# A decoder layer on one core: a scaling moved from ScalarE to VectorE, two copies made one, and five pieces of work put elsewhere in their queues

## The chip, the cores and the metric

The kernel runs on 1 core of one Trainium2 chip. The metric is device time in microseconds, the median of several executions. Engines are named as in the profile: PE is TensorE (PEld its weight loads), DVE is VectorE, ACT is ScalarE, POOL is GpSimd and SP is SyncE, which issues all the DMAs here.

## The reference

One layer of a decoder in fp32: attention in the layer, cross attention, and a mixture of eight experts, each behind a layer norm and with a residual add. x is (8, 112, 512), the context (8, 375, 512).

```python
x = x + _L0_attn_ref(_layernorm(x), Wq, Wkv, Wo, bo)
x = x + _L0_xattn_ref(_layernorm(x), ctx_2048, ...)
x = x + _L0_ffn_ref(_layernorm(x), Wg, Wu, Wd, Wr, temperature)

# cross attention, 16 heads of 32, an image part of 257 keys and a text part of 118
q = rms_norm(linear(x, q_w, q_b), norm_q_w)
k, v = rms_norm(linear(ctx_txt, k_w, k_b), norm_k_w), linear(ctx_txt, v_w, v_b)
k_img, v_img = rms_norm(linear(ctx_img, k_img_w, k_img_b), norm_k_img_w), linear(ctx_img, v_img_w, v_img_b)
out = linear(attention(q, k, v) + attention(q, k_img, v_img), o_w, o_b)

# experts
weights = _golden_weights(x, Wr, temperature)
h = silu(x @ Wg[e]) * (x @ Wu[e])
out = sum over e of weights[e] * (h @ Wd[e])
```

With 112 tokens, a window of 64 to each side and 64 global tokens, the first attention's mask allows nothing, so every score is the same constant and its result is a mean over the tokens of a batch. The kernel computes it in that form.

## The kernel before

Each engine has a queue of its own, written out by hand in Python loops, with semaphores between them. Products in fp32 are made of three matmuls on a high and a low part of each operand (`mm3`, lines 318 to 320): ScalarE rounds to the high part (`hi`, L852), and VectorE or GpSimd subtracts for the rest (`lo`, L1234; `wv_lo`, `o_rest`, `e_rest` on GpSimd).

**Stages.** Up to about 60 us: text keys, the first layer norm and attention, and keys and values of batch 0. Up to about 100 us: keys of batch 1 and the queries of the first half. From 100 to 320 us: the attention loop of 32 steps `n` (batch `b`, group `g` of four heads), which also holds keys and values of batches 2 to 7, and, from step 24 on, the output projection, the third layer norm's transposes and the start of expert 0. After 320 us: the experts.

**PE's units and the ring.** `UNITS` (L67 to L84) is PE's order of dense units: `("k0", b)` to `("k3", b)` keys, `("v0", b)` to `("v2", b)` values, `("s", b)` the square sums of the keys (`square_sums`, L490 and L491), `("vl",)` the values of the last image keys, `("pv", n)` the weighted sum (L651), `("o", j)` the output projection of token tile `j`, `("t2", j)` the transposes of its normed tokens (L668). They take two PSUM banks (`RING`) in turns. `begin(unit)` makes PE wait until the unit two places earlier has been read out. Keys, values and `vl` are read by ScalarE, square sums by VectorE (`key_mean`, L1289), projections by VectorE's residual add (`x2_add`, L1445), `t2` by ScalarE and then VectorE (`xt_out`, `xt_rest`).

**A step `n` on PE**: `pv(n - 1)`; `turn(n, 0)` and `turn(n, 1)`, which transpose the probabilities of the first two key tiles to banks 4 and 5 (L635); `scores(n + 2)` to banks 0 to 3 (L618); then the step's first dense unit, `turn(n, 2)` to bank 4 again, and the second dense unit. From step 26 on `turn(n, 2)` comes ahead of the first unit. `STEPS` names the two units of each step.

**A step on the others.** ScalarE: the copies of the two turned tiles (`turned`, L1000, each 128x448), the key or query root, `split_o`, `xt_out`, the exponentials of four heads of step `n + 2` (`exps`, L993, two activations for a head) with the reads of dense units between them, in the tail the root of the layer norm and its scaling `x2_norm` (L1023), and splits of coming weights (`wo_split`, `split_e`). VectorE: reciprocals of the row sums of step `n + 1` (L1423), `x2_add`, `diagonal` (L1435), six maxima (L1418), the third turned tile's copy (`turned`, L1429), key scaling (L1301, L1303), and in the tail `x2_sums` and `x2_rstd`, which ends in `nmr` (L1457), the bias of ScalarE's scaling. GpSimd: squares of the keys (L1796 to L1799) and of the text (L1777 to L1780), the normalising of step `n + 1` (L1846), which needs the reciprocals, rests of operands (L1851, L1857), and at the steps of `BIAS_STEPS` a bias add on one token tile of X (`add_bias`, L1820).

In the tail step 30's VectorE work is in this order: `reciprocals(31)`, `x2_add(5)`, `diagonal(29)`, `x2_sums(5)`, `x2_rstd(5)`, `turned(30)`, `t_parts(4)`. In step 30 ScalarE does `turned`, `x2_root(5)`, `xt_out(4)`, `x2_norm(5)`, and then `split_e(0, 1, 2, C)`, on which the last two of GpSimd's `eu_lo` wait.

Of the kernel before, what the change touches and what calls it, by code (L numbers as in the profile page):

```python
# [67 lines left out]
UNITS += [(u, 0) for u in ("k0", "k1", "k2", "k3", "v0", "v1", "s", "v2")] + [("vl",)]  # L68
# [5 lines left out]
BIAS_STEPS = (2, 6, 10, 11, 14, 15, 18)  # L74
# [34 lines left out]
def decoder(nc, x, ctxT, ctx_txt, ctx_last, wkv, wo_attn, bo4, wkT, wkiT, wvT, wviT, wqT, woT, ob, cols,  # L109
            wg, wu, wd, wr, out):  # L110
    with ExitStack() as ctx:
# [36 lines left out]
        nmr = at("nmr", 4928, [P, NT])  # L148
# [17 lines left out]
        pt = [at(f"pt{i}", A4 + 24064 + 1792 * i, [P, R * S]) for i in range(3)]  # L166
# [85 lines left out]
        def operands(t, s, u):  # L252
# [45 lines left out]
        wo_hi_done, wo_lo_done, ot_hi_done, ot_lo_done, ln2_var, ln2_root, ln2_done, xn2_done = (  # L298
            sem(n) for n in ("wo_hi_done", "wo_lo_done", "ot_hi_done", "ot_lo_done", "ln2_var", "ln2_root",
                             "ln2_done", "xn2_done"))  # L300
# [138 lines left out]
        def _(pe):  # L439
# [119 lines left out]
            values(0, 1)  # L559
            square_sums(0)  # L560
            values(0, 2)
# [61 lines left out]
            def turn(n, t):  # L623
                if t == 0:
                    pe.wait_ge(norm_done, 2 * n + 2)
                if t < 2 and n:
                    if t == 0:
                        pe.wait_ge(pt2_done, n)
                    else:
                        pe.wait_ge(pt01_done, 2 * n)  # L630
                if t == 2:
                    pe.wait_ge(pt01_done, 2 * n + 1)
# [6 lines left out]
            def pv(n):  # L639

                b, g = divmod(n, G)
                pe.wait_ge(pt01_done, 2 * n + 2)
# [93 lines left out]
            for n in range(N):  # L736
# [11 lines left out]
                if n >= 4 * (B - 2) + 2:  # L748

                    turn(n, 2)  # L750
                    dense(STEPS[n][0])
                else:
                    dense(STEPS[n][0])
                    turn(n, 2)
# [92 lines left out]
        def _(act):  # L847
# [148 lines left out]
            def turned(n, t):  # L996
                act.wait_ge(turn_mm, 3 * n + t + 1)
                if n:
                    act.wait_ge(fill_mm, AT["pv", n - 1] + 1)
                act.activation(pt[t][:, :], ps[:, 4 + t, 0:R * S], ACT.Copy).then_inc(pt01_done, 1)  # L1000
# [17 lines left out]

            def x2_norm(b):
                act.wait_ge(ln2_done, b + 1)  # L1020
                if b >= 2:
                    act.wait_ge(fill_mm, AT["t2", b - 2] + 1)
                act.activation(xn2[b % 2][:], X[:, b, :], ACT.Identity, bias=nmr[:, b:b + 1],  # L1023
                               scale=rstd[:, b:b + 1]).then_inc(xn2_done, 1)
# [30 lines left out]
            def attend(n):  # L1055
                b, g = divmod(n, G)
                m = n - 4 * (B - 2)
                turned(n, 0)
                turned(n, 1)
# [11 lines left out]
                if m == NT - 1:  # L1071
                    x2_norm(m - 1)
                first = STEPS[n][0] if m < 2 else None
                if n + 2 < N:
                    exps(n + 2, 0, 1)
                dense_out(first)
                if n + 2 < N:
                    exps(n + 2, 1, 2)
                if n + 2 < N:
                    exps(n + 2, 2, 3 if m >= 1 else 4)  # L1080
# [8 lines left out]
                if 1 <= m < NT - 1:  # L1089
                    x2_norm(m - 1)  # L1090
                if g == 1 and b + 3 < B:
                    ctx_split(b + 3)
                if n == N - 10:
                    wo_split(0)
                    wo_split(1)
                elif n == N - 9:
                    split_o(0)
                    wo_split(2)
                    wo_split(3)
# [47 lines left out]
            x2_norm(NT - 1)  # L1147
# [82 lines left out]
        def _(dve):  # L1230
# [153 lines left out]
            key_mean(0)  # L1384
            ln1_sums(1)
            for i in range(2):
                dve.wait_ge(wq_hi_done, i + 1)
                lo(wq_lo[i][:], wq_raw[i][:], wq_hi[i][:]).then_inc(wq_lo_done, 1)
            xt1_rest(0)
# [62 lines left out]
            def x2_rstd(b):  # L1452
# [4 lines left out]
                dve.scalar_tensor_tensor(nmr[:, s], mv[:, b, 0:1], -1.0, rstd[:, s], ALU.mult, ALU.mult).then_inc(ln2_done, 1)  # L1457
# [37 lines left out]
            def attend(n):  # L1495
# [17 lines left out]
                if m >= 5:  # L1513
                    if m < NT:
                        x2_sums(m - 1)
                    if m == NT - 1:
                        x2_rstd(m - 1)
# [12 lines left out]
                if b and b < B - 1:  # L1530
                    if g == 0:
                        key_refine(b + 1)
                    elif g == 1:
                        key_norm(b + 1, 0)
                        if m == 1:
                            x2_rstd(0)
# [3 lines left out]
                if 2 <= m < NT - 1:  # L1540
                    x2_rstd(m - 1)
# [153 lines left out]
            x2_rstd(NT - 1)  # L1695
# [315 lines left out]
```

## Time and profile before

| | us |
|---|---|
| time, median of 3 runs | 764.56 (763.76 to 764.69) |
| the profiled execution | 764.23 |
| its span, first to last instruction | 762.4 |
| PE busy | 740.3 (97%) |
| VectorE busy | 497.7 (65%) |
| ScalarE busy | 382.4 (50%) |
| GpSimd busy | 495.8 (65%) |

The granted clock of TensorE is 1.00 over the whole span. PE's share is near nine tenths or above in each of the forty slices but the first. The chain of work that ended last is made of PE for 80% of the span, VectorE for 10% and GpSimd for 5%. A busy time of PE is a sum of overlapping matmuls, so what counts there is the distance from start to start, and an idle time before an instruction with its releaser.

### The profile page before, as it was taken

To read this page: it belongs to the slowest core of one execution; us is meant where nothing else is said; L and a number is where in the kernel's file an instruction comes from. 1 tells how busy PE (TensorE), PEld (TensorE's weight loads), DVE (VectorE), ACT (ScalarE), POOL (GpSimd) and SP (SyncE) were. 2 spreads that over 40 slices of the span, in tenths; PEclk is the share of its full clock that TensorE was granted. 3 is DMA by queue.
4 is the path that set the end of the run, shared out by engine and by line. 5 is a ranking of instruction groups with operands and counts; after the bars stand their busy time and mean duration, and the time that the engine had idled before them with its cause. 6 is when DMAs were issued, how large, how long until landed. Compare 5 with 4: busy or idle time off the path is not lost.

```text
span 762.4 us, 12382 instructions
## 1 busy us (share of the span) xinstructions
PE 740.3 (97%) x4605; PEld 625.1 (82%) x4605; DVE 497.7 (65%) x837; ACT 382.4 (50%) x955; POOL 495.8 (65%) x407
## 2 busy tenths in 40 slices
PE   5999999999999998999999999999999999999998
PEld 4879787777777766889899898898898898898986
DVE  5578666779787798758646548449358367466473
ACT  4633678788787789645244333234133333334220
POOL 2854258788887676629397948947758668659500
PEclk9999999999999999999999999999999999999999
DMA  8621011011010111250012031021111111120102
GB/s 338 257 74 43 1 42 43 2 43 43 2 44 1 58 56 57 74 189 1 1 72 94 1 111 55 24 88 55 56 56 56 55 56 57 56 80 30 56 1 96
DMA packets 21434, 48.12 MB, mean 63 GB/s; under 512 B 1920, under 2 KB 3456, under 8 KB 20864
## 3 DMA queue, kind: packets, MB, share of 16 engines
q1 hardware_dynamic: 21376, 47.34, 17.6%
q8 instruction: 37, 0.61, 0.3%
q14 instruction: 21, 0.17, 0.1%
HBM read 43.65 MB, written 1.84 MB: 60 GB/s over the span
## 4 chain that ended last, share of the span: by engine, by line
PE 80%; DVE 10%; POOL 5%; issue 3%; ACT 2%; DMA 1%; SPq 0%; DVEq 0%; ACTq 0%; POOLq 0%
PE ps L318 24%; PE ps L319 23%; PE ps L320 23%; PE ps L635 3%; POOL prob L1846 3%; PE ps L618 2%; DVE tmp L1618 2%; DVE blk L1623 2%; PE ps L651 2%; DVE h_lo L1234 1%; DVE nmax L1418 1%; DVE u L1618 1%; DMA txt_raw<-in_ctx_txt 1%; ACT prob L993 1%; POOL ksq L1779 1%
## 5 line engine op out<-in xcount | busy, mean ns | idle before, releaser
L1846 POOL TENSOR_TENSOR prob<-prob,prec 112x1028 f32<-112x1028 f32 x64 | 91.7, 1455 | 35.6 <-DVE prec L1423 34.8
L993 ACT ACTIVATE prob<-ps,nmax 112x257 f32<-112x257 f32 (+1 forms) x256 | 103.2, 426 | 15.2 <-DVE nmax L1418 15.2
L1948 POOL TENSOR_TENSOR w_res<-w_raw,w_hi 128x512 fp32r<-128x512 f32 x56 | 89.8, 1614 | 29.6 <-ACT w_hi L852 29.0
L1634 DVE SCALAR_TENSOR_TENSOR acc<-ps,wtok,acc 128x512 f32<-128x512 f32 x56 | 41.7, 748 | 72.8 <-PE ps L320 72.7
L318 PE MATMUL ps<-ed_hi,h_hi 128*128 128x512 f32 x224 | 88.0, 393 | 1.1 <-DVE h_lo L1234 0.9
L319 PE MATMUL ps<-ed_lo,h_hi 128*128 128x512 f32 x224 | 87.3, 390 | 0.0
L320 PE MATMUL ps<-ed_hi,h_lo 128*128 128x512 f32 x224 | 87.3, 390 | 0.0
L319 PE MATMUL ps<-t_lo,w_hi 128*128 128x448 f32 x224 | 82.0, 366 | 0.0
L318 PE MATMUL ps<-t_hi,w_hi 128*128 128x448 f32 x224 | 81.9, 365 | 0.0
L1857 POOL TENSOR_TENSOR ed_lo<-ed_raw,ed_hi 128x512 fp32r<-128x512 f32 x32 | 41.2, 1317 | 53.7 <-ACT ed_hi L852 53.7
L1418 DVE TENSOR_REDUCE nmax<-ps 112x1 f32<-112x257 f32 (+1 forms) x192 | 65.2, 409 | 11.6 <-PE ps L618 11.4
L1184 ACT ACTIVATE blk<-blk 128x896 f32<-128x896 f32 x28 | 26.7, 954 | 90.7 <-DVE blk L1618 90.7
L852 ACT ACTIVATE h_hi<-blk 128x896 fp32r<-128x896 f32 x28 | 26.8, 958 | 89.8 <-DVE blk L1623 89.8
L1948 POOL TENSOR_TENSOR s_lo<-s_raw,w_hi 128x512 fp32r<-128x512 f32 x42 | 65.7, 1565 | 0.0
L318 PE MATMUL ps<-xt_hi,w_hi 128*128 128x448 f32 x168 | 61.5, 366 | 0.0
L319 PE MATMUL ps<-xt_lo,w_hi 128*128 128x448 f32 x168 | 61.5, 366 | 0.0
L852 ACT ACTIVATE w_hi<-s_raw 128x512 fp32r<-128x512 f32 x42 | 26.1, 620 | 60.8 <-POOL s_raw L1944 60.8
L993 ACT ACTIVATION_READ_ACCUMULATOR prob<-ps,nmax 112x1 f32 x256 | 54.9, 215 | 0.0
L635 PE MATMUL ps<-ident,prob 112*128 112x112 f32 (+1 forms) x384 | 49.4, 264 | 4.9 <-ACT pt L1000 4.0
L635 PEld LDWEIGHTS ps<-ident,prob 112*128 112x128 f32 (+1 forms) x384 | 39.1, 139 | 16.7 <-ACT pt L1000 7.8
L318 PEld LDWEIGHTS ps<-ed_hi,h_hi 128*128 128x128 f32 x224 | 42.0, 188 | 12.5 <-DVE h_lo L1234 3.2
L320 PEld LDWEIGHTS ps<-ed_hi,h_lo 128*128 128x128 f32 x224 | 42.0, 188 | 8.8
(287 smaller groups left out, 2027.7 us busy)
## 6 DMA issues: line engine op xcount, KB each, us to landing
ed_raw<-in_wd SPq DMA_DIRECT2D x8, 1024.0 KB, 5.5
w_raw<-in_wg SPq DMA_DIRECT2D x7, 1024.0 KB, 5.5
w_raw<-in_wu SPq DMA_DIRECT2D x7, 1024.0 KB, 5.6
ctx_raw<-in_ctxT SPq DMA_DIRECT2D x8, 768.0 KB, 4.6
txt_raw<-in_ctx_txt SPq DMA_DIRECT2D x2, 944.0 KB, 6.6
X<-in_x SPq DMA_DIRECT2D x1, 1792.0 KB, 11.9
acc<-X SPq DMA_DIRECT2D x7, 256.0 KB, 4.7
out<-acc SPq DMA_DIRECT2D x7, 256.0 KB, 2.0
```

The source lines that it names most:

```text
L318: pe.matmul(o, wh, xh, start=first, stop=False)
L319: pe.matmul(o, wh, xl, start=False, stop=False)
L320: return pe.matmul(o, wl, xh, start=False, stop=last)
L635: mm = pe.transpose(ps[0:k, 4 + t % 2, r * S:(r + 1) * S], prob[n % G][:, r, t * P:t * P + k], ident[0:S, 0:S])
L852: return act.activation(o, i, ACT.Copy)
L993: act.activation(prob[g][:, r, k0:k1], ps[0:S, r, k0:k1], ACT.Exp, bias=nmax[:, g, r, kind:kind + 1], accum_out=psums[:, g, r, kind:kind + ...
L1184: act.activation(blk[i][:], blk[i][:], ACT.Silu).then_inc(block_silu, 1)
L1418: dve.tensor_reduce(nmax[:, g, r, kind], ps[0:S, r, k0:k1], AX.X, ALU.max, negate=True).then_inc(max_done, 1)
L1634: dve.scalar_tensor_tensor(acc[:, j, :], ps[:, down_bank(e, j), :], wtok[:, j, e:e + 1], acc[:, j, :], ALU.mult, ALU.add).then_inc(acc_don ...
L1846: pool.tensor_tensor(p, p, prec[:, g, :, kind:kind + 1].to_broadcast([S, R, k1 - k0]), ALU.mult)\
L1857: pool.tensor_tensor(lo[:, c0:c1, :], raw[:, c0:c1, :], f(w[:, c0:c1, :]), ALU.subtract)\
L1948: pool.tensor_tensor(results[u][i], sources[u][i], f(w_hi[u][i][:]), ALU.subtract).then_inc(w_lo_done[u], 1)
```

## The change

- `UNITS`: in batch 0 the square sums `s` stand behind `v2`, not ahead of it; PE's program follows. VectorE's `key_mean(0)` moves behind `ln1_sums(1)` and the two rests of `wq`.
- `BIAS_STEPS`: GpSimd's bias adds go from steps 2, 6, 10, 11, 14, 15, 18 to 2, 6, 10, 14, 15, 18, 19.
- The two turned tiles `pt0` and `pt1`, which lie next to each other, become one tile `pt01`. ScalarE copies both banks with one activation (128x896) once both transposes are done. PE waits for that one copy.
- ScalarE's scaling of the third layer norm goes to VectorE as a `tensor_scalar` with the mean subtracted and the product by `rstd`; `nmr` and its semaphore go away.
- From step 26 on PE does the first dense unit ahead of `turn(n, 2)`, as in all other steps.
- ScalarE does the exponentials of two heads, not one, ahead of the read of the first unit, where that unit isn't keys.
- All four splits of Wo stand in step 22, not two in 22 and two in 23.

```diff
 UNITS = [("kt", t, c) for t in range(2) for c in range(C)]
-UNITS += [(u, 0) for u in ("k0", "k1", "k2", "k3", "v0", "v1", "s", "v2")] + [("vl",)]
+UNITS += [(u, 0) for u in ("k0", "k1", "k2", "k3", "v0", "v1", "v2", "s")] + [("vl",)]
 UNITS += [(f"k{c}", 1) for c in range(C)] + [("q", 0, c) for c in range(C)]
...
-BIAS_STEPS = (2, 6, 10, 11, 14, 15, 18)
+BIAS_STEPS = (2, 6, 10, 14, 15, 18, 19)
...
-        nmr = at("nmr", 4928, [P, NT])
...
         prob = [at(f"prob{i}", A4 + 6016 * i, [S, R, KEYS]) for i in range(4)]
-        pt = [at(f"pt{i}", A4 + 24064 + 1792 * i, [P, R * S]) for i in range(3)]
+        pt01 = at("pt01", A4 + 24064, [P, 2, R * S])
+        pt = [pt01[:, 0, :], pt01[:, 1, :], at("pt2", A4 + 24064 + 3584, [P, R * S])[:]]
         A5 = A4 + 34816
...
             values(0, 1)
+            values(0, 2)
             square_sums(0)
-            values(0, 2)
             last_values()
...
                     else:
-                        pe.wait_ge(pt01_done, 2 * n)
+                        pe.wait_ge(pt01_done, n)
                 if t == 2:
-                    pe.wait_ge(pt01_done, 2 * n + 1)
+                    pe.wait_ge(pt01_done, n + 1)
                 k = TILE[t]
...
                 b, g = divmod(n, G)
-                pe.wait_ge(pt01_done, 2 * n + 2)
+                pe.wait_ge(pt01_done, n + 1)
                 pe.wait_ge(pt2_done, n + 1)
...
                     first_product(0, 0, 0, False)
-                if n >= 4 * (B - 2) + 2:
-
-                    turn(n, 2)
-                    dense(STEPS[n][0])
-                else:
-                    dense(STEPS[n][0])
-                    turn(n, 2)
+                dense(STEPS[n][0])
+                turn(n, 2)
                 dense(STEPS[n][1])
...
-            def turned(n, t):
-                act.wait_ge(turn_mm, 3 * n + t + 1)
+            def turned(n):
+                act.wait_ge(turn_mm, 3 * n + 2)
                 if n:
                     act.wait_ge(fill_mm, AT["pv", n - 1] + 1)
-                act.activation(pt[t][:, :], ps[:, 4 + t, 0:R * S], ACT.Copy).then_inc(pt01_done, 1)
+                act.activation(pt01[:], ps[:, 4:6, 0:R * S], ACT.Copy).then_inc(pt01_done, 1)
...
                 root(lnr0[:, b:b + 1], lnx[:, b:b + 1]).then_inc(ln2_root, 1)
-
-            def x2_norm(b):
-                act.wait_ge(ln2_done, b + 1)
-                if b >= 2:
-                    act.wait_ge(fill_mm, AT["t2", b - 2] + 1)
-                act.activation(xn2[b % 2][:], X[:, b, :], ACT.Identity, bias=nmr[:, b:b + 1],
-                               scale=rstd[:, b:b + 1]).then_inc(xn2_done, 1)
...
                 m = n - 4 * (B - 2)
-                turned(n, 0)
-                turned(n, 1)
+                turned(n)
                 if g == 0 and b and b < B - 1:
...
                     xt_out(m - 2)
-                if m == NT - 1:
-                    x2_norm(m - 1)
                 first = STEPS[n][0] if m < 2 else None
+
+                heads = 1 if first and first[0][0] == "k" else 2
                 if n + 2 < N:
-                    exps(n + 2, 0, 1)
+                    exps(n + 2, 0, heads)
                 dense_out(first)
                 if n + 2 < N:
-                    exps(n + 2, 1, 2)
-                if n + 2 < N:
-                    exps(n + 2, 2, 3 if m >= 1 else 4)
+                    exps(n + 2, heads, 3 if m >= 1 else 4)
                 if m == 6:
...
                 dense_out(STEPS[n][1])
-                if 1 <= m < NT - 1:
-                    x2_norm(m - 1)
                 if g == 1 and b + 3 < B:
...
                 if n == N - 10:
-                    wo_split(0)
-                    wo_split(1)
+                    for c in range(C):
+                        wo_split(c)
                 elif n == N - 9:
                     split_o(0)
-                    wo_split(2)
-                    wo_split(3)
                 elif n == N - 7:
...
             x2_root(NT - 1)
-            x2_norm(NT - 1)
             silus(0, 0, 0)
...
             ctx_rest(1)
-            key_mean(0)
             ln1_sums(1)
...
                 lo(wq_lo[i][:], wq_raw[i][:], wq_hi[i][:]).then_inc(wq_lo_done, 1)
+            key_mean(0)
             xt1_rest(0)
...
-            def x2_rstd(b):
+            def x2_norm(b):
                 s = slice(b, b + 1)
...
                 dve.wait_ge(dve_own, own.next())
-                dve.scalar_tensor_tensor(nmr[:, s], mv[:, b, 0:1], -1.0, rstd[:, s], ALU.mult, ALU.mult).then_inc(ln2_done, 1)
+
+                if b >= 2:
+                    dve.wait_ge(fill_mm, AT["t2", b - 2] + 1)
+                dve.tensor_scalar(xn2[b % 2][:], X[:, b, :], mv[:, b, 0:1], rstd[:, s], ALU.subtract, ALU.mult).then_inc(xn2_done, 1)
...
                     if m == NT - 1:
-                        x2_rstd(m - 1)
+                        x2_norm(m - 1)
                     turned(n)
...
                         if m == 1:
-                            x2_rstd(0)
+                            x2_norm(0)
                         key_norm(b + 1, 1)
...
                 if 2 <= m < NT - 1:
-                    x2_rstd(m - 1)
+                    x2_norm(m - 1)
                 if g == 2 and b + 3 < B:
...
             x2_sums(NT - 1)
-            x2_rstd(NT - 1)
+            x2_norm(NT - 1)
             product(0, 0, 0)
```

## Rows read from the trace of the kernel before

**Rows 1.** The page's first part, each engine's busy time.

```profile
PE 740.3 (97%) x4605; PEld 625.1 (82%) x4605; DVE 497.7 (65%) x837; ACT 382.4 (50%) x955; POOL 495.8 (65%) x407
```

**Rows 2.** Stages: window, its us, busy PE, PEld, DVE, ACT, POOL, PEclk, DMA, GB/s.

```profile
258.00:320.00 62.00, 56.43 (x524) 42.04 (x524) 51.31 (x147) 53.10 (x178) 41.13 (x32) 1.00 0.11 36
320.00:762.40 442.40, 437.81 (x2068) 384.27 (x2063) 258.69 (x283) 151.31 (x209) 279.27 (x191) 1.00 0.18 61
```

**Rows 3.** Waits of PE, 258 to 320 us: total us, times, longest.

```profile
PE ps L635 <- ACT pt L1000: 4.0, 6, 1.2
```

**Rows 4.** Timeline of PE, 51.9 to 59.2: start, us, what, idle before and releaser.

```profile
52.87 0.67 PE L490 MATMUL ps<-ksum,ones 128*128 128x258 f32 x2 [0.71 <-issue]
...
56.37 0.39 PE L318 MATMUL ps<-wvi_hi,last_hi 128*128 128x512 f32 x1
...
59.09 0.28 PE L318 MATMUL ps<-ctx_hi,wki_hi 128*128 128x258 f32 x1
```

**Rows 5.** Timeline of VectorE, 51.9 to 60.5.

```profile
55.42 0.54 DVE L1289 TENSOR_SCALAR kx<-ps 128x376 f32<-128x376 f32 x1
55.88 1.87 DVE L1246 BATCH_NORM_STATS2 stats<-X 128x6 f32<-128x512 f32 x3
...
58.21 2.35 DVE L1234 TENSOR_TENSOR wq_lo<-wq_raw,wq_hi 128x1536 fp32r<-128x1536 f32 x2
```

**Rows 6.** Timeline of VectorE, 181 to 185.5.

```profile
182.26 1.58 DVE L1319 SCALAR_TENSOR_TENSOR qsq<-qsq,KX 128x448 f32<-128x448 f32 x1
...
184.54 0.20 DVE L1423 RECIPROCAL prec<-psums 112x8 f32<-112x8 f32 x1
```

**Rows 7.** Timeline of GpSimd, 181 to 197.

```profile
181.71 1.65 POOL L1820 TENSOR_TENSOR X<-X,ob_sb 128x512 f32<-128x512 f32 x1
184.81 2.84 POOL L1846 TENSOR_TENSOR prob<-prob,prec 112x1028 f32<-112x1028 f32 x2 [1.45 <-DVE prec L1423]
```

**Rows 8.** Line 1319, its other instance: ns min/median/max.

```profile
L1319 DVE SCALAR_TENSOR_TENSOR qa<-qa,qr x1: 624/624/624, 85.9 to 85.9; 128x448 f32<-128x448 f32 x1
```

**Rows 9.** Timeline of PE at four places.

```profile
185.21 0.39 PE L318 MATMUL ps<-ctx_hi,wki_hi 128*128 128x258 f32 x1 [0.65 <-DVE kx L1289]
...
197.14 0.99 PE L635 MATMUL ps<-ident,prob 112*128 112x112 f32 x8 [0.41 <-POOL prob L1846]
...
257.99 0.98 PE L635 MATMUL ps<-ident,prob 112*128 112x112 f32 x8 [0.49 <-POOL prob L1846]
...
315.99 0.78 PE L651 MATMUL ps<-pt,VR 128*32 128x112 f32 x24 [0.49 <-issue]
```

**Rows 10.** Timeline of GpSimd, 231 to 241.

```profile
240.05 1.91 POOL L1846 TENSOR_TENSOR prob<-prob,prec 112x1028 f32<-112x1028 f32 x1 [2.51 <-DVE prec L1423]
```

**Rows 11.** Lines 1023, 1277, 1180: ns min/median/max; last, ScalarE's timeline at 289.

```profile
L1023 ACT ACTIVATE xn<-X,nmr,rstd x7: 813/814/817, 281.0 to 331.0; 128x512 f32<-128x512 f32 x7
...
L1277 DVE TENSOR_SCALAR xn<-X,mv,rstd x7: 536/547/1043, 52.8 to 70.6; 128x512 f32<-128x512 f32 x7
...
L1180 ACT ACTIVATE s1p<-ps x14: 899/921/922, 374.4 to 724.7; 128x896 f32<-128x896 f32 x14
...
289.19 0.95 ACT L1000 ACTIVATE pt<-ps 128x448 f32<-128x448 f32 x2
```

**Rows 12.** Stage table again, step 27 alone (same columns).

```profile
286.87:294.21 7.34, 6.40 (x65) 4.70 (x61) 6.57 (x23) 7.05 (x26) 5.35 (x4) 1.00 0.00 1
```

**Rows 13.** Timeline of VectorE, 309.5 to 317.

```profile
312.70 1.21 DVE L1240 SCALAR_TENSOR_TENSOR lna<-lna,lnx 128x1 f32<-128x1 f32 x1
313.94 1.21 DVE L1242 SCALAR_TENSOR_TENSOR rstd<-lna,lnr 128x1 f32<-128x1 f32 x1
...
315.27 0.62 DVE L1429 COPY pt<-ps 120x448 f32<-120x448 f32 x1
```

**Rows 14.** Timeline of GpSimd, 309.5 to 319.

```profile
312.61 2.53 POOL L1857 TENSOR_TENSOR eu_lo<-eu_raw,eu_hi 128x512 fp32r<-128x512 f32 x2
317.22 2.50 POOL L1857 TENSOR_TENSOR eu_lo<-eu_raw,eu_hi 128x512 fp32r<-128x512 f32 x2 [2.08 <-ACT eu_hi L852]
```

More of the change, by code:

```diff
@@ L297, in decoder @@
                              "pt2_done"))
-        wo_hi_done, wo_lo_done, ot_hi_done, ot_lo_done, ln2_var, ln2_root, ln2_done, xn2_done = (
-            sem(n) for n in ("wo_hi_done", "wo_lo_done", "ot_hi_done", "ot_lo_done", "ln2_var", "ln2_root",
-                             "ln2_done", "xn2_done"))
+        wo_hi_done, wo_lo_done, ot_hi_done, ot_lo_done, ln2_var, ln2_root, xn2_done = (
+            sem(n) for n in ("wo_hi_done", "wo_lo_done", "ot_hi_done", "ot_lo_done", "ln2_var", "ln2_root", "xn2_done"))
         xt_hi_done, wr_zero, wr_hi_done, wr_lo_done, router_act, router_dve = (
```

## The prediction

> **What bounds the kernel now.** I read the busy shares first: PE is busy 740.3 us of a 762.4 us span [rows 1]. So the most that any edit can win is PE's idle time, and the question is where that idle time lies. The stage table [rows 2] answers: from 320 us to the end, PE is busy 437.81 of 442.4 us, and the change touches nothing there. The stretch from 258 to 320 us has 5.6 us of idle PE, and the waits of that stretch say for whom: ScalarE's copy of turned probabilities, 4.0 us in 6 waits [rows 3]. The rest is single holes of under a microsecond that I read in PE's timeline: one before the first square sums at 52.87 us [rows 4], and those at 185.21, 197.14, 257.99 and 315.99 us [rows 9]. Every part below is judged by one test: does it fill or open a hole on PE? Elsewhere the work hides behind PE. I number the steps of the attention loop by `n` (0 to 31).
>
> **First square sums moved behind the third values unit.** PE now waits 0.71 us, and with the start-up about 0.85 us, before the `ones` matmul at 52.87 [rows 4], because GpSimd's squares are late. With the values unit (53.52 to 56.37, so 2.85 us) put first, that hole is gone: values at 52.0, sums at 54.85, last values at about 55.6 (ScalarE frees the bank only after its `wq` splits, 0.1 to 0.2 us), end at 58.3. Next comes `keys(1, 0)`, which needs the bank of the sums. Two banks take turns, so it waits for the unit two before it. Today that is a values unit that ScalarE has read long before. After the change it is the sums, read by `key_mean(0)` on VectorE, and that read is moved too, behind `ln1_sums(1)` and both `wq` rests. VectorE's order [rows 5]: the kx read starts at 55.42, the statistics at 55.88, the `wq` rests at 58.21 and they take 2.35 us. Without the read, all moves up by 0.46 us: statistics 55.42, rests 57.75, read 60.01 to 60.55. `keys(1, 0)` starts at 60.6 and not at 59.09 [rows 4]. That is **+1.5 us** on PE, with little room: VectorE has no gap in that stretch. PE is full up to 100 us, so nothing later takes this back. Bounds: +1.3 to +1.7.
>
> **The bias add taken out of step 11.** GpSimd's add stands at 181.71 and takes 1.65 us [rows 7]. Within it VectorE's `L1319` takes 1.58 us [rows 6]; the same operation on the other half of the tokens took 0.624 us [rows 8]. It ends 0.48 us after the add does, so it waited for it. The reciprocals at 184.54 and the kx read behind it then come 0.95 us late, which is PE's hole of 0.65 us at 185.21, and GpSimd, which waited 1.45 us for those reciprocals [rows 7], runs without a pause up to the hole of 0.41 us at 197.14 [rows 9]. With the add gone VectorE is 0.95 us earlier, PE's first hole closes, and the second is limited by GpSimd's 0.95 us: **-1.0 us** (bounds -0.3, if another pair of operations meets there, and -1.1). The add comes back at step 19; GpSimd has 2.51 us without work there [rows 10], so it is hidden. It would cost up to 0.6 us if that pause went.
>
> **Exponentials ahead of the values' copy.** For steps whose first unit is a values unit, ScalarE does two heads before it waits for that unit. This brings the reciprocals of step 20 forward, from which GpSimd runs in one piece from 240.05 to the hole of 0.49 us at 257.99 [rows 9, 10]; the new add in step 19 takes part of that back. **-0.2 us** (0 to -0.5).
>
> **Two turned copies as one.** No row of before has this copy, but `s1p<-ps` is the same form over two banks: 0.921 us. Two copies back to back take 0.95 us [rows 11]. So nothing is won in ScalarE's time. The first bank comes free about 0.4 us later. Up to step 23 a dense unit lies between, and 0.4 us is hidden; from step 24 to 29 the reordered PE queue or the later limit below covers it. In step 31 nothing does: 0.3 us, counted below.
>
> **Norm's scaling to VectorE, Wo's splits one step earlier, third transposes behind the second operand's.** ScalarE loses a 0.814 us instruction, VectorE gets one like `L1277`, 0.547 us alone (0.46 from start to start in a row of them), and loses a small one of 0.08 us: +0.38 us. A step such as 27 takes 7.34 us with ScalarE busy 7.05, VectorE 6.57 and PE 6.40 [rows 12]. ScalarE falls to 6.3. VectorE rises to 6.95 and now sets the step, since PE's second-operand transposes want a bank that VectorE's residual add frees, and that add now stands behind the scaling. So the step becomes 6.95, 0.4 us less, not the 0.9 that PE would allow. Wo's splits done early let the first projection start 0.7 us sooner. Over steps 24 to 29 I get 2.0 us.
>
> **Most of it is given back in step 30.** There VectorE's refinement runs against GpSimd's rests of `eu`: two 128x1 operations take 1.21 us each instead of 0.16, each one waiting out one GpSimd instruction, and the copy behind them starts only at 315.27, so PE is late by 0.49 us at 315.99 [rows 9, 13]. GpSimd then had a pause of 2.08 us, since ScalarE's second split of `eu` waited behind the scaling [rows 14]. With the scaling off ScalarE this split comes early, GpSimd's four rests lie back to back, and VectorE has a third operation to put between them, the new scaling, ahead of the copy `turned(30)`, for which PE waits. Two or three waits of 1.26 us (2.53 for two, [rows 14]) stand on the path. Three leave 0.1 us of the 2.0, two leave 1.3, none would leave 2.2, with the 0.3 us of the merged copy in them. I can't tell two from three, as the instructions meet within 0.1 us, and take the middle: **-0.7 us**.
>
> The Trainium skill bears on this. Its page "SBUF — State Buffer", section "Who interferes with whom", says that a VectorE instruction with two SBUF inputs, or a `tensor_scalar` in a mode of two ports, excludes a GpSimd instruction that reads SBUF, the later one waiting for all of it. By that rule the moved scaling is exposed. The trace agrees: `L1277` took 1.043 us once [rows 11], and that was beside a GpSimd product. "VectorE: DVE Perf Modes", section "Mode 2×_2P — use both read ports for one tensor", gives two results per cycle for such an fp32 operation; its 512 elements would by an estimate from that page's clock take 0.27 us, which would lower VectorE's step by 0.2 us. The row says 0.547 and I keep that.
>
> **The sum.** +1.5 - 1.0 - 0.2 - 0.7 = -0.4 us. The profiled execution took 764.23 us (span 762.4 and 1.8 around it), so 763.8; against the median of 764.56 this is **764.2 us**. Its own range, with two or three waits, is 763.5 to 764.9.
>
> **Rivals.** *No collision in step 30.* The work of steps 24 to 29 shifts by 2 us, and VectorE's refinement could fall before GpSimd's rests. Then the tail gives 2.2 and the total is -1.9: 762.7. For it: the operations meet within 0.1 us. Against: GpSimd starts its rests right after its normalising, both set by the same reciprocals. *The collision spreads; slower.* If the scaling meets GpSimd's rests in steps 27 to 29 too, VectorE's step is 6.95 + 1.26 = 8.2 where it was 7.34, and without the key scaling (0.65) 7.5 where it was 7.1 to 7.4. It decides from the point where the scaling costs VectorE over 0.8 us in a step. That is +0.9, +0.4, +0.1 instead of -1.2, the early steps keep their 0.8, and step 30 takes 0.3: with +1.5 and -1.2 about +1.6: 766.2. Against it: GpSimd ends its rests some 5.4 us after the reciprocals, VectorE scales at 5.7. *The relief on ScalarE does nothing,* since the true limit is VectorE already (6.57 busy of 7.34): then only the first three parts are left, +0.3, less what step 11 fails to give: 764.9 to 765.6. *The hole before `keys(1, 0)` isn't there*: -1.9, 762.7; it speaks against this that the counter it waits for can't be complete without that read.
>
> **Chances.** Forecast 0.43 (764.2); no collision 0.20 (762.7); spread 0.15 (766.2); no relief 0.14 (765.2); no early hole 0.08 (762.7). A measurement of this kernel can tell about 0.2% from no change, 1.5 us, so faster is below 763.0 and slower above 766.1. Faster 0.27, same 0.56, slower 0.17. The range 762.2 to 766.3 takes in all the rivals' times but the outer tails.
>
> **What would show it.** The early hole: PE idle about 2.2 us before the first `wki` matmul of batch 1, ended by `kx`. Step 11: `L1319` near 0.62 and no hole by `kx` at the same place. Tail: PE's waits for `pt` nearly gone, replaced by waits for `X`, steps of 6.9 then 6.5 us. Step 30: the scaling over 1.2 us long and a hole of 1 to 2.5 us before the weighted sum. The prediction fails if the early hole is under 1 us, or if the scaling is never long.

## The result, and the profile after

The changed kernel takes 767.83 us (median; 767.25 to 768.66) and the kernel before 764.56. The ratio is 1.0045, with a 95% interval of 1.0032 to 1.0057: slower by 3.3 us, where 764.2 us and a range up to 766.3 were forecast. The profiled execution took 767.25 us, and its page begins with

```profile
span 765.8 us, 12284 instructions
...
PE 741.2 (97%) x4605; PEld 626.5 (82%) x4605; DVE 497.1 (65%) x837; ACT 376.9 (49%) x916; POOL 494.8 (65%) x407
```

PE has almost the busy time of [rows 1], and the span is 3.4 us longer. The stage table (columns as in [rows 2]) has 5.9 us of idle PE from 258 to 320 us where [rows 2] have 5.6, and 5.9 us after 320 us where they have 4.6, since step 31 now begins about there. Near 62 us there is something new in its PEclk column.

```profile
60.00:64.00 4.00, 2.73 (x14) 2.73 (x15) 1.22 (x3) 0.00 (x0) 0.00 (x0) 0.71 0.54 174
64.00:68.00 4.00, 4.00 (x31) 4.00 (x30) 1.64 (x3) 2.90 (x8) 1.48 (x3) 0.86 0.06 23
...
258.00:320.00 62.00, 56.08 (x519) 42.02 (x518) 55.75 (x145) 47.90 (x166) 42.15 (x34) 1.00 0.10 35
320.00:765.80 445.80, 439.90 (x2103) 386.34 (x2102) 259.14 (x286) 151.94 (x210) 278.77 (x191) 1.00 0.18 61
```

The granted clock is 0.71 and 0.86 in two neighbouring stretches of 4 us. It has two levels, 2.4 and 1.2 GHz (1.00 and 0.50). So it was at the lower one for (0.29 + 0.14) x 4 / 0.5 = 3.4 us; the trace's clock events give 3.41 us from 61.7. PE's timeline shows what PE did before: the hole (idle time of PE) ahead of `keys(1, 0)`. The rows under it are `keys` in step 11, two holes in step 14, and those of steps 30 and 31.

```profile
58.86 0.39 PE L319 MATMUL ps<-wvi_hi,last_lo 128*128 128x512 f32 x1
61.27 0.39 PE L317 MATMUL ps<-ctx_hi,wki_hi 128*128 128x258 f32 x1 [2.02 <-DVE kx L1268]
...
187.56 0.39 PE L317 MATMUL ps<-ctx_hi,wki_hi 128*128 128x258 f32 x1
...
199.51 0.99 PE L634 MATMUL ps<-ident,prob 112*128 112x112 f32 x8 [0.43 <-POOL prob L1828]
201.15 0.90 PE L617 MATMUL ps<-KR,QF 32*112 32x376 f32 x8 [0.65 <-issue]
...
319.10 0.79 PE L650 MATMUL ps<-pt,VR 128*32 128x112 f32 x24 [2.73 <-issue]
...
321.81 0.60 PE L634 MATMUL ps<-ident,prob 112*120 112x112 f32 x4 [0.57 <-ACT pt L994]
```

The waits of PE from 258 to 325 us (columns as in [rows 3]) show that the waits for ScalarE's `pt` fell from 4.0 to 0.9 us, and that two waits ahead of the weighted sum and three for `X` took their place:

```profile
PE ps L650 <- issue: 3.5, 2, 2.7
PE ps L667 <- DVE X L1424: 1.8, 3, 0.9
PE ps L634 <- ACT pt L994: 0.9, 3, 0.6
PE ps L650 <- DVE xt_lo L1213: 0.7, 1, 0.7
```

VectorE's timeline: step 11, and then step 30, with the moved scaling as `L1439`.

```profile
185.56 0.62 DVE L1298 SCALAR_TENSOR_TENSOR qsq<-qsq,KX 128x448 f32<-128x448 f32 x1
...
312.32 0.63 DVE L1217 TENSOR_TENSOR lna<-lnr 128x1 f32<-128x1 f32 x1 [0.50 <-ACT lnr L852]
312.98 1.20 DVE L1219 SCALAR_TENSOR_TENSOR lna<-lna,lnx 128x1 f32<-128x1 f32 x1
314.22 3.67 DVE L1221 SCALAR_TENSOR_TENSOR rstd<-lna,lnr 128x1 f32<-128x1 f32 x1
317.92 0.55 DVE L1439 TENSOR_SCALAR xn<-X,mv,rstd 128x512 f32<-128x512 f32 x1
318.38 0.62 DVE L1408 COPY pt<-ps 120x448 f32<-120x448 f32 x1
```

GpSimd's timeline beside it, and ScalarE's:

```profile
312.89 4.98 POOL L1839 TENSOR_TENSOR eu_lo<-eu_raw,eu_hi 128x512 fp32r<-128x512 f32 x4
```

```profile
314.06 1.05 ACT L846 ACTIVATE eu_hi<-eu_raw 128x1024 fp32r<-128x1024 f32 x1
```

The four rests of `eu` are one unbroken run of 4.98 us, where [rows 14] had two pairs with 2.08 us between. The 128x1 operation `L1221` starts at 314.22 and ends at 317.89, just as that run ends (317.87): it waited out three GpSimd instructions. `L1219` ahead of it, in the same run, waited out one, as each such operation did in [rows 13]. ScalarE's second split of `eu` ended at 315.11, before GpSimd was ready for its second pair at about 315.4; in the kernel before, GpSimd had to wait for that split until 317.22.

I set the same block of PE (first transposes, and the start of each step's weighted sum) of one trace against the other. The later start of the changed kernel's block, in us:

```
first transposes          +3.78   start of this execution 0.64, hole 1.54, clock 1.60
weighted sum of step 3    +3.78
step 8                    +3.36
step 12                   +2.36
step 14                   +3.05
step 22                   +2.59
step 23                   +2.01
step 29                   +0.93
step 30                   +3.11
step 31                   +3.86
end                       +3.40
```

The hole: `keys(1, 0)` starts 61.27 - 59.09 [rows 4] = 2.18 later, 0.64 of it from the start of this execution, which differs from one to the next. The clock: from `keys(1, 0)` to the first transposes it is 42.32 us, and 40.72 before. So the front costs 3.14 us, the steps up to 29 win 2.85, and steps 30 and 31 lose 2.93. The last 0.46 us (3.86 to 3.40) also shows in the kernel below that changes the front alone (3.91 to 3.49), but hardly in the same with its hole filled (3.41 to 3.39). It varies from trace to trace, and I leave it out.

### The profile page after: what moved, and what is told of

Its sections match the earlier page's. It is cut to its first block, busy times and chain, and to the rows that moved or that the text cites. A ratio compares the mean times of both kernels' runs of the same rounds, so it can differ in the third digit from the quotient of the medians.

```text
span 765.8 us, 12284 instructions
## 1 busy us (share of the span) xinstructions
PE 741.2 (97%) x4605; PEld 626.5 (82%) x4605; DVE 497.1 (65%) x837; ACT 376.9 (49%) x916; POOL 494.8 (65%) x407
## 4 chain that ended last, share of the span: by engine, by line
PE 81%; DVE 14%; issue 2%; POOL 1%; DMA 1%; ACT 0%; SPq 0%; DVEq 0%; POOLq 0%; ACTq 0%
PE ps L317 24%; PE ps L318 23%; PE ps L319 23%; PE ps L634 4%; PE ps L617 3%; PE ps L650 2%; DVE tmp L1600 2%; DVE blk L1605 2%; DVE nmax L1397 1%; DVE h_lo L1213 1%; DVE u L1600 1%; DVE stats L1225 1%; POOL prob L1828 1%; DMA txt_raw<-in_ctx_txt 1%; DVE pt L1408 1%
## 5 line engine op out<-in xcount | busy, mean ns | idle before, releaser
L318 PEld LDWEIGHTS ps<-ed_lo,h_hi 128*128 128x128 f32 x224 | 42.1, 188 | 8.5
```

Of the source, the lines that this page charges most:

```text
L318: pe.matmul(o, wh, xl, start=False, stop=False)
```

## The experiments

Each ran in five rounds against the kernel before on the same chip (764.6 us, and 765.16 for the four in the middle: the mean early, the rests later, the bias alone, and both mended). The start differs from execution to execution (the first image keys begin between 34.85 and 37.11 us in the fourteen traces), so traces are read from the first transposes on ("counted from there"), and times by their medians. Between the groups the kernel before itself differs by 0.6 us, so smaller differences between them mean nothing.

**The front part alone**, on the kernel before: the order of square sums and third values (in `UNITS` too, not shown), and `key_mean(0)` moved.

```diff
-            square_sums(0)
             values(0, 2)
+            square_sums(0)
             last_values()
...
             ctx_rest(1)
-            key_mean(0)
             ln1_sums(1)
...
                 lo(wq_lo[i][:], wq_raw[i][:], wq_hi[i][:]).then_inc(wq_lo_done, 1)
+            key_mean(0)
```

> The kernel before with the front part alone: square sums behind the third values unit, and VectorE's read of them behind the rests of wq. Theory A (the hole before keys(1, 0) costs its own length less the old hole, 1.5 us, and on top it makes the granted clock fall to half for 3.4 us, which costs another 1.6 us): 3.1 us over before, 767.7, with a granted clock below 1 once after about 64 us. Rival B (the clock falls for another reason, in the attention loop's state or by chance): 1.5 us over before, 766.1, and no half clock.

It took 767.72 us, ratio 1.0046 (1.0034 to 1.0058). In its trace PE is 3.91 us late at the first transposes, and stays at 3.90 to 3.93 to step 31: nothing later takes it back or adds to it. This part alone is as slow as the whole change.

```profile
60.00:64.00 4.00, 2.61 (x14) 2.61 (x15) 1.34 (x3) 0.00 (x0) 0.00 (x0) 0.74 0.52 162
64.00:68.00 4.00, 4.00 (x30) 4.00 (x29) 1.51 (x3) 2.80 (x7) 1.34 (x3) 0.83 0.09 35
```

**The same with the hole filled**: nine matmuls on data that is there, into bank 5, which nobody reads at that point. They add work whose result is thrown away.

```diff
+            for i in range(9):
+                pe.matmul(ps[:, 5, :], last_hi[:, i % C, :], wvi_hi[:, i % C, :], start=True, stop=True)
             keys(1, 0)
```

> The kernel before with the front part alone, which took 767.7, and nine matmuls of 128x512 that nobody reads in the hole before keys(1, 0). Nothing that the program waits for changes. Theory A2: the half clock of 3.41 us goes, and with it 1.6 us; 766.1. Rival B (the hole costs 3 us by itself): 767.7.

It took 766.09 us, ratio 1.0027 (1.0017 to 1.0037), 1.6 us less than without them, though `keys(1, 0)` starts no earlier. The ranges of the times overlap (765.19 to 768.36, and 766.54 to 769.43 without the filling). The mean clocks don't, but for one: they are 0.999 or 1.000 in all ten executions with the filling, and 0.997 or 0.998 in four of the five without it, 0.999 in the fastest.

```profile
60.19 2.20 PE L593 MATMUL ps<-wvi_hi,last_hi 128*128 128x512 f32 x9
62.43 0.39 PE L318 MATMUL ps<-ctx_hi,wki_hi 128*128 128x258 f32 x1
```

```profile
60.00:64.00 4.00, 3.96 (x24) 3.23 (x23) 2.37 (x3) 0.59 (x1) 0.00 (x0) 1.00 0.28 62
```

The clock stays at 1.00, and from `keys(1, 0)` to the first transposes it is 40.84 us where the kernel without the filling has 42.33. So the front costs 3.1 us in two halves: 1.5 for the hole, 1.6 for the clock where it falls behind it.

**The change without its front part**: the first diff undone, the rest of the change kept.

> The changed kernel with the front part undone, all else kept. Theory A: the clock stays at 1.00, the time is that of the changed kernel less 3.1 us, 764.7, so the rest of the change is worth nothing in sum, its gains up to step 29 being eaten in steps 30 and 31. Rival B: less 1.5 us, 766.3, with the half clock still there.

It took 765.43 us, ratio 1.0011 (1.0001 to 1.0022): 2.4 us less than the whole change, not the full 3.1. Its executions fall in two groups by their mean clock: six at 0.998 or 0.999 took 764.14 to 765.43, five at 0.995 or less took 765.73 to 767.63. The trace is of the second kind and shows where:

```profile
317.00:320.00 3.00, 2.84 (x16) 2.23 (x16) 0.55 (x2) 1.45 (x2) 0.00 (x0) 0.57 0.00 0
320.00:324.00 4.00, 3.24 (x30) 2.62 (x30) 3.58 (x10) 0.63 (x1) 0.62 (x1) 0.50 0.65 193
```

The clock is at its lower level for 6.83 us behind step 30's hole of 2.76 us. The same hole was there in the whole change's trace, with no fall behind it. So it has a second price in part of the executions.

**The whole change with the front hole filled** by the same nine matmuls.

> The changed kernel with nine matmuls of 128x512 into bank 5, which nothing reads, ahead of keys(1, 0): about 2.05 us of work for TensorE in the hole of 2.02 us, which keeps its length. Theory A: the clock doesn't fall, and the time is 1.6 us shorter than that of the changed kernel, 766.2, though nothing that the program needs comes earlier. Rival B, the hole alone costs: no change or a little slower, 767.8 to 768.0.

It took 767.38 us, ratio 1.0043 (1.0031 to 1.0055): only 0.45 us better, a miss. The early clock is mended (1.00 from 60 to 68 us, and 40.85 us from `keys(1, 0)` to the first transposes), but now the tail has the fall that the whole change's trace had not:

```profile
316.00:324.00 8.00, 5.03 (x65) 3.97 (x66) 4.99 (x11) 1.45 (x2) 0.82 (x1) 0.79 0.02 6
```

That is 0.21 x 8 / 0.5 = 3.4 us at the lower level. One of its five executions had a mean clock of 1.000, three 0.997 and one 0.993. In the trace the fill was undone by a second fall behind another hole. But the execution at 1.000 took 767.38 us, no less than those at 0.997 (766.78 to 767.55), so the falls don't account for all of the miss; the rest stays open. By itself this run doesn't decide; the front part alone, with and without the filling, does.

**Step 30: the refinement and the scaling behind the copy** for which PE waits.

```diff
-                    if m == NT - 1:
-                        x2_norm(m - 1)
                     turned(n)
+                    if m == NT - 1:
+                        x2_norm(m - 1)
```

> The changed kernel with VectorE's refinement and scaling of step 30 behind the copy of the third turned tile, not ahead of it. Theory A (the hole of 2.73 us before the weighted sum of step 30 is that copy, held by a 128x1 operation of 3.67 us that waits behind GpSimd's rests of eu): that hole goes, 2.7 us less, 765.1; part may come back in step 31, whose second-operand transposes want the scaling, so 765.1 to 766.0. Rival C (the hole is set by the maxima or by ScalarE's copy): no change, 767.8.

It took 768.63 us, ratio 1.0047 (1.0031 to 1.0064): a miss. Step 30's weighted sum does start 4.94 us sooner against before than in the whole change (-1.83 for +3.11), 2.16 of which stand already at the first transposes. But a hole of 2.19 us opens one step later, ahead of the second operand's transposes:

```profile
312.36 3.41 DVE L1217 TENSOR_TENSOR lna<-lnr 128x1 f32<-128x1 f32 x1
315.80 0.16 DVE L1219 SCALAR_TENSOR_TENSOR lna<-lna,lnx 128x1 f32<-128x1 f32 x1
316.00 0.16 DVE L1221 SCALAR_TENSOR_TENSOR rstd<-lna,lnr 128x1 f32<-128x1 f32 x1
316.19 0.55 DVE L1439 TENSOR_SCALAR xn<-X,mv,rstd 128x512 f32<-128x512 f32 x1
```

```profile
320.00:324.00 4.00, 4.00 (x33) 3.40 (x32) 3.75 (x9) 0.63 (x1) 1.47 (x1) 0.60 0.92 289
```

This time it is `L1217` that waits out the rest of the run; the two behind it, with the run over, take 0.16 us. From the weighted sum of step 29 to the end this trace loses 2.46 us on before, as much as the whole change's trace, but now with a fall of 3.41 us in it, from 319.77. By the 1.6 us that such a fall cost at the front, the new order would win about as much by itself (an estimate), and the clock takes it back. Two executions at a mean clock of 0.998 took 764.75 and 765.1, four at 0.993 took 768.61 to 769.11.

The front of this trace shows something else. The hole ahead of `keys(1, 0)` is there, as long as in the others, and the clock does not fall behind it:

```profile
60.64 0.39 PE L317 MATMUL ps<-ctx_hi,wki_hi 128*128 128x258 f32 x1 [2.04 <-DVE kx L1268]
```

```profile
60.00:64.00 4.00, 3.36 (x28) 3.36 (x29) 1.12 (x3) 1.26 (x4) 0.62 (x1) 1.00 0.62 197
```

From `keys(1, 0)` to the first transposes it is 40.79 us, as in before. So of the four traces with that hole unfilled, three have the fall behind it and one has not.

**GpSimd's last two rests later**, which cuts that run in two and leaves VectorE's order alone. They wait for step 30's copy.

```diff
                 elif m >= 6:
+                    if m == 7:
+                        pool.wait_ge(pt2_done, N - 1)
```

> The changed kernel with GpSimd's last two rests of eu held until VectorE's copy of the third turned tile of step 30 is done. Theory A (GpSimd's four rests lie back to back and shut VectorE out): the 3.67 us operation falls to about 1.2 us, the hole before the weighted sum of step 30 from 2.73 to about 0.3 us, and the time by 2.2 us to 765.6. Rival C (that operation is long for a reason of VectorE's own): no change, 767.8.

It took 764.13 us, ratio 0.9986 (0.9975 to 0.9998), 3.7 us less than the whole change and more than was expected.

```profile
313.25 2.52 POOL L1839 TENSOR_TENSOR eu_lo<-eu_raw,eu_hi 128x512 fp32r<-128x512 f32 x2
316.98 2.51 POOL L1839 TENSOR_TENSOR eu_lo<-eu_raw,eu_hi 128x512 fp32r<-128x512 f32 x2 [1.21 <-DVE pt L1408]
```

```profile
313.35 1.20 DVE L1219 SCALAR_TENSOR_TENSOR lna<-lna,lnx 128x1 f32<-128x1 f32 x1
314.58 1.22 DVE L1221 SCALAR_TENSOR_TENSOR rstd<-lna,lnr 128x1 f32<-128x1 f32 x1
```

```profile
317.01 0.79 PE L650 MATMUL ps<-pt,VR 128*32 128x112 f32 x24 [0.28 <-issue]
```

`L1221` takes 1.22 us instead of 3.67, and the hole 0.28 instead of 2.73: 2.45 us each. The trace still has the front hole and the fall behind it. The five executions with a mean clock of 0.997 or 0.998, which is what one fall of 3.41 us makes of 764, took 764.78 to 766.10 (median 765.15), 2.7 us less than the whole change; so the 2.45 us are found in the times. The seven at 0.999 or more took 762.58 to 764.17: in these even the front's fall seems to be missing, as in the trace before this one; that would explain why the median is below the forecast. What decides whether the clock falls behind the same hole stays open.

**`key_mean(0)` alone put back**, PE's order kept as changed.

```diff
             ctx_rest(1)
+            key_mean(0)
             ln1_sums(1)
...
                 lo(wq_lo[i][:], wq_raw[i][:], wq_hi[i][:]).then_inc(wq_lo_done, 1)
-            key_mean(0)
```

> The changed kernel with VectorE's read of the square sums back at its old place, ahead of the statistics; PE's new order of units is kept. Theory A: no hole before keys(1, 0), no half clock, and the old hole of 0.7 us before the square sums stays closed, so 0.5 to 0.7 us under the kernel with the whole front undone: 764.1. Rival D (the new order of units is itself at fault, by ScalarE's late read of the third values): a hole of over 1 us stays before the last values or the keys, 765.5 or more.

It took 764.44 us, ratio 0.9995 (0.9982 to 1.0008). That is 3.4 us under the whole change, where 3.7 was expected: the front's whole price is that one read standing behind the rests of `wq`. PE's new order by itself wins something. From the first image keys to `keys(1, 0)` this trace needs 23.08 us and before 23.75, since the hole of 0.71 us in [rows 4] is closed. Here too five executions at a mean clock of 0.999 or more took 762.53 to 764.54, and seven at 0.995 or less took 764.29 to 767.47.

**The bias steps alone**, on the kernel before.

```diff
-BIAS_STEPS = (2, 6, 10, 11, 14, 15, 18)
+BIAS_STEPS = (2, 6, 10, 14, 15, 18, 19)
```

> The kernel before with the bias adds' steps changed alone. Theory A: VectorE's operation of 1.58 us at step 11 takes 0.62, PE's hole at 185.2 closes (0.7 us), and the hole of 0.4 us two steps on moves; 0.3 to 1.0 us under before: 763.6 to 764.3. Rival E (the add at step 19 costs there what it saved): no change, 764.6.

It took 764.65 us, ratio 0.9992 (0.9983 to 1.0002). The trace, counted from the first transposes, wins 0.73 us at step 12 and another 0.24 at step 14, and keeps 1.0 to step 31. The hole of 0.41 us in [rows 9] is now

```profile
195.72 0.98 PE L635 MATMUL ps<-ident,prob 112*128 112x112 f32 x8 [0.17 <-POOL prob L1846]
```

The median shows 0.5 us of it, which is within what a measurement can't tell from nothing.

**Both mended: `key_mean(0)` early and the scaling behind the copy**, the two diffs shown for these parts together.

> The changed kernel with both repairs: the read of the square sums at its old place and the scaling of step 30 behind the copy. Theory A: the two gains add up, 3.7 and 2.0 to 2.7 us from 767.8: 761.4 to 762.1, under both kernels. Rival F (PE is then held by something else in the tail, of the same length): 764 or more.

It took 764.61 us, ratio 0.9998 (0.9989 to 1.0007): a miss by 2.5 us. The lower clock level lasts 6.83 us, from 316.2, and all its executions have a mean clock of 0.995 to 0.997. As above, a hole of 2.19 us opened in step 31, and the clock fell behind it.

**`key_mean(0)` early and the rests later**, again two diffs shown above together: both causes removed.

> The changed kernel with the read of the square sums at its old place and GpSimd's last two rests of eu held until the copy of step 30. The two repairs' predecessors gave 764.4 and 764.1. Theory A2 (the change's loss is the early hole and the hole of step 30, each with the half clock behind it, and under them lie gains of some 3 us up to step 29): 2.5 to 3 us under before, about 762, granted clock 1.00 to the end of step 31. Rival G (the half clock comes in this kernel's executions wherever the holes are): still below 1, and 763.5 or more.

It took 761.10 us, ratio 0.9959 (0.9946 to 0.9973), faster than both kernels. No fall of the clock shows, and no execution has a mean below 1.000.

```profile
311.93 0.79 PE L650 MATMUL ps<-pt,VR 128*32 128x112 f32 x24 [0.28 <-issue]
314.64 0.60 PE L634 MATMUL ps<-ident,prob 112*120 112x112 f32 x4 [0.57 <-ACT pt L994]
316.00 0.79 PE L650 MATMUL ps<-pt,VR 128*32 128x112 f32 x24 [0.77 <-issue]
```

**The same with the two turned copies apart again.** The core of the diff:

```diff
-            def turned(n):
-                act.wait_ge(turn_mm, 3 * n + 2)
+            def turned(n, t):
+                act.wait_ge(turn_mm, 3 * n + t + 1)
...
-                act.activation(pt01[:], ps[:, 4:6, 0:R * S], ACT.Copy).then_inc(pt01_done, 1)
+                act.activation(pt[t], ps[:, 4 + t, 0:R * S], ACT.Copy).then_inc(pt01_done, 1)
```

> The kernel with both repairs (mean early, rests later), with the two turned tiles copied by two activations again. My term for the one copy: 0.3 us in step 31 and nothing elsewhere, so 0.3 us under the kernel with both repairs. Rival H (the merged copy also saves time up to step 23, where the trace of the changed kernel gains 0.28 and 0.15 us at steps 4 and 8): 0.5 to 1 us over it.

It took 760.58 us, ratio 0.9953 (0.9941 to 0.9966), the best of all, 4.0 us under the kernel before. The copies, first of this kernel and then of the one with the merged copy, in ScalarE's timeline:

```profile
313.87 0.98 ACT L994 ACTIVATE pt<-ps 128x448 f32<-128x448 f32 x2 [2.89 <-PE ps L634]
```

```profile
313.67 0.92 ACT L994 ACTIVATE pt<-ps 128x896 f32<-128x896 f32 x1 [3.27 <-PE ps L634]
```

0.98 against 0.92 us: next to nothing is won by one copy over two banks. From step 30 to 31 the kernel with two copies needs 3.32 us, as before, and the one with the merged copy 4.07, since its third transposes wait 0.57 us for the first bank. The medians differ by 0.5, with ranges that overlap.

**`key_mean(0)` early and the scaling back on ScalarE**, with `nmr`, its semaphore and the scalings' old places as in the kernel before. The rests are not held back here. The core of the diff:

```diff
-                dve.tensor_scalar(xn2[b % 2][:], X[:, b, :], mv[:, b, 0:1], rstd[:, s], ALU.subtract, ALU.mult).then_inc(xn2_done, 1)
+                dve.scalar_tensor_tensor(nmr[:, s], mv[:, b, 0:1], -1.0, rstd[:, s], ALU.mult, ALU.mult).then_inc(ln2_done, 1)
...
+                act.activation(xn2[b % 2][:], X[:, b, :], ACT.Identity, bias=nmr[:, b:b + 1],
+                               scale=rstd[:, b:b + 1]).then_inc(xn2_done, 1)
```

> The changed kernel with the read of the square sums at its old place and the scaling of the third layer norm back on ScalarE, with its bias tile. The scaling's own gain by my steps is 0.4 us in each of steps 26 to 29. Theory A2: steps 26 to 29 take 7.1 to 7.4 us as in the kernel before, and steps 30 and 31 about 11.3, since GpSimd's last rests wait for ScalarE again; 1 us over the kernel with both repairs, 763. Rival I (the gain of the tail is Wo's splits and PE's order alone): the same time as the kernel with both repairs.

It took 761.70 us, ratio 0.9963 (0.9950 to 0.9975), 1.3 us under what was expected. Against the kernel that differs in the scaling's engine alone (764.44 us), it is 2.7 us faster: moving the scaling to VectorE was the loss of step 30. Against the one that cured step 30 in the other way (761.10) it is equal within the ranges. GpSimd's run is cut in two again, since ScalarE's second split comes behind the scaling:

```profile
308.84 2.52 POOL L1851 TENSOR_TENSOR eu_lo<-eu_raw,eu_hi 128x512 fp32r<-128x512 f32 x2
313.44 2.51 POOL L1851 TENSOR_TENSOR eu_lo<-eu_raw,eu_hi 128x512 fp32r<-128x512 f32 x2 [2.08 <-ACT eu_hi L848]
```

The 2.08 us is the pause of [rows 14]. From step 22 to step 29 this trace wins 2.15 us on before, and the one with the scaling on VectorE 1.62. So what the steps before 30 win comes with either engine, and VectorE brought nothing there in these traces. Rival I was right.

## Why the prediction was wrong

The forecast was wrong in the sign of its sum, -0.4 where the medians have +3.3 and the profiled executions +3.0 (767.25 for 764.23). Set beside the traces, the forecast added +1.5 for the front, -1.2 up to step 23, -2.0 for steps 24 to 29 and +1.3 for steps 30 and 31; measured are +3.14, -1.77, -1.08 and +2.93, in sum +3.2. Two steps of the prediction failed, the front's and step 30's, at 1.6 us each, and steps 24 to 29 gave 0.9 less than they should. By its steps:

- **First square sums, +1.5.** Place, releaser and length held: idle 2.02 us, ended by `kx`, 1.54 us net of the start. *The term failed by what it left out*: I priced a hole by its own length. Behind it the granted clock fell to its lower level for 3.41 us, which is 1.6 us more, shown by the front part alone with and without the filling (767.72 and 766.09). The kernel before had no hole as long: the longest in its attention loop took 1.2 us [rows 3], at a clock of 1.00. So its profile couldn't tell whether a hole of 2 us brings a fall; I should have kept that as an unknown cost, and as a rival.
- **The bias add, -1.0.** Held: `L1298` takes 0.62 us for 1.58 [rows 6], PE runs into `keys` at 187.56 without a hole, step 12 is 1.00 earlier. On its own the edit gave 1.0 in the trace.
- **Exponentials ahead, -0.2.** The rest of what steps 4 to 23 win is 1.77 - 0.99 (the bias alone) = 0.8 us. It is spread over steps 4, 8, 12, 16, 20 and 23 (0.15 to 0.6 each, the hole at 257.99 of [rows 9] gone among it), and 0.9 is lost at step 14, where the scores wait 0.65 us. The merged copy isn't its cause (it stays with two copies). The exponentials, and for step 23 Wo's splits, are what is left. No run tried them alone.
- **Steps 24 to 29, -2.0.** Over-sized: from the weighted sum of step 23 to that of step 29 the kernel wins 1.08 us. The mechanism is as put: waits for `X` (1.8 us in 3) took the place of those for `pt`. But a step is 7.09 or 7.70 us at the end (steps 28 and 29), not 6.95. And the rival that relief on ScalarE does nothing was right for the scaling itself, as its return to ScalarE showed.
- **Step 30, "two or three waits of 1.26 us".** *This is the second failed step.* The place held (hole 2.73 us where 1 to 2.5 was named), its engine and its cause too. The price per operation failed: I let each VectorE operation wait out one GpSimd instruction and then run, as [rows 13] show it. Beside an unbroken run of GpSimd one operation waited out three. The collision took the refinement to 5.6 us (312.32 to 317.92, where the scaling starts), and steps 30 and 31 lost 2.93 us, so the tail is +1.85 (-1.08 + 2.93) and not -0.7. Cutting the run gave back 2.45 us of it. Why `L1219` got in after one instruction of the same run and `L1221` only at its end, no run here shows. The test that I had set, a long scaling, was itself wrong: it stayed at 0.55 us, and the wait fell on the operation ahead of it.
- **The merged copy, 0.3.** 0.75 us in step 31.
- **Two sums of the prediction are off.** With three waits its own terms give +0.2, so its range ends at 764.8 and not 764.9. "The collision spreads" adds up to +1.2 and 765.8 (+1.5 - 1.2, +1.4 - 0.8, +0.3), not +1.6 and 766.2. Neither changes the account.

"The collision spreads" came nearest in time, by luck, since its mechanism is wrong: all seven scalings take the same time, as the row by line shows. In this trace no GpSimd instruction stood beside any of them, so whether the scaling itself would wait for one remains untested.

```profile
L1439 DVE TENSOR_SCALAR xn<-X,mv,rstd x7: 545/547/549, 281.7 to 334.6; 128x512 f32<-128x512 f32 x7
```

The Trainium skill's "SBUF — State Buffer", section "Who interferes with whom", lets a VectorE instruction with two SBUF inputs, as `L1221` has, and a GpSimd instruction that reads SBUF exclude each other, the later one waiting for all of the earlier. By that rule `L1221` should have waited out the one GpSimd instruction that was under way at 314.22, until about 315.4. For that first one the trace agrees; but the wait went on to 317.89, through two more that GpSimd started while VectorE's stood waiting, and the measurement decides.

## What to carry to other kernels

A hole on PE is priced by its length and by what the granted clock does behind it; if the kernel before has none of that length, the clock's part is unknown and belongs in the range, and it may come in some executions and not in others. Before an operation on VectorE is moved, look at what GpSimd runs beside it, and whether the freed engine will feed GpSimd sooner: a pause on GpSimd that costs nothing can be what lets VectorE through. A fix that moves a wait behind the next consumer only moves the hole, and here the clock fell behind the new one; the two edits that removed the causes took 3.4 and 3.7 us off the changed kernel alone, and 6.7 together.

## What the runs showed of the hardware that was not expected

- TensorE's clock fell to its lower level for 3.41 us behind a single idle of 2.02 to 2.08 us, in three of the four traces that had it; that cost 1.6 us. In the fourth an idle of 2.04 us at the same place left the clock at 1.00. Of four traces with a hole of 2.7 us at step 30, two had a fall behind it (3.41 and 6.83 us); behind the hole of 2.19 us at step 31 both traces had one (3.41 and 6.83 us). The longest hole of the kernel before in its loop, 1.2 us, had none.
- A 128x1 operation on VectorE was held for 3.67 us, through three GpSimd instructions of 1.24 us that ran back to back. It took 1.22 us when GpSimd paused after the one under way.
- One ScalarE copy over two banks took 0.92 us, two copies back to back 0.98: the saving is 0.06 us, and the first bank is freed later.
